# Cross-attention and a quantised feed-forward on one core: all attention operands as pairs of half-precision numbers with scales worked out on the chip

**Profiler page.** The page is one execution under the profiler, slowest core; times in us unless marked ns, Lnnn a source line. Parts: engine busy times, 40 slices in busy tenths (PEclk is TensorE's granted clock), DMA queues, the critical chain, the costliest instruction groups (busy, mean ns, idle before and its releaser), DMA issues.

```text
span 764.2 us, 15462 instructions
## 1 busy us (share of the span) xinstructions
PE 740.2 (97%) x5016; PEld 638.0 (83%) x5016; DVE 533.2 (70%) x1151; ACT 465.2 (61%) x1763; POOL 295.8 (39%) x442
## 2 busy tenths in 40 slices
PE   7799999999999999999999999999999999979997
PEld 6689888899998889999888899998889888755663
DVE  6877766666666666666666666666666889967984
ACT  5555565665565656555566565565655677755884
POOL 3654444434443443444344434443443344510200
PEclk9999999999999999999999999999999999989998
DMA  8453344333344433333444333344434355510011
GB/s 292 101 122 83 87 97 94 81 78 87 87 94 94 94 88 74 86 87 89 94 94 94 80 76 87 88 94 94 94 90 117 71 149 154 140 31 1 28 42 42
DMA packets 127667, 70.32 MB, mean 92 GB/s; under 512 B 107024, under 2 KB 113296, under 8 KB 127632
## 3 DMA queue, kind: packets, MB, share of 16 engines
q1 hardware_dynamic: 127632, 69.90, 38.0%
HBM read 42.60 MB, written 2.10 MB: 58 GB/s over the span
## 4 chain that ended last, share of the span: by engine, by line
PE 85%; DVE 6%; ACT 3%; DMA 2%; POOL 2%; issue 1%; SPq 1%; DVEq 0%; POOLq 0%; ACTq 0%
PE b_o L1100 8%; PE b_o L1102 7%; PE b_o L1101 7%; PE b_q L1100 7%; PE b_kv L1100 7%; PE b_kv L1101 7%; PE b_kv L1102 7%; PE b_q L1102 7%; PE b_q L1101 7%; PE b_pt L1152 4%; PE b_o L1264 2%; PE b_ot L1100 2%; PE b_s L1100 2%; PE b_ot L1101 2%; PE b_ot L1102 2%; PE b_s L1102 2%
## 5 line engine op out<-in xcount | busy, mean ns | idle before, releaser
L514 ACT ACTIVATE prob<-b_s,s_neg,wstat 128x128 f32<-128x128 f32 x256 | 113.8, 455 | 64.1 <-DVE s_neg L749 64.1
L1100 PE MATMUL b_kv<-w_parts,kvt_hi 128*128 (+1 forms) x512 | 149.7, 292 | 2.0 <-DVE kvt_lo L725 2.0
L1102 PE MATMUL b_kv<-w_parts,kvt_lo 128*128 (+1 forms) x512 | 144.5, 282 | 0.0
L1101 PE MATMUL b_kv<-w_parts,kvt_hi 128*128 (+1 forms) x512 | 144.4, 282 | 0.0
L418 POOL TENSOR_TENSOR qs<-qn,qs 128x512 f16<-128x512 f32 x64 | 76.9, 1202 | 173.4 <-DVE qs L743 173.4
L747 DVE TENSOR_REDUCE s_max<-b_s 128x4 f32<-128x512 f32 x64 | 44.1, 689 | 94.0 <-PE b_s L1102 94.0
L1100 PE MATMUL b_o<-w_parts,ot_hi 128*128 (+1 forms) x256 | 101.8, 398 | 6.8 <-DVE ot_lo L771 6.5
L1100 PE MATMUL b_q<-w_parts,kvt_hi 128*128 (+1 forms) x256 | 105.3, 411 | 0.2 <-DVE w_parts L697 0.2
L1102 PE MATMUL b_o<-w_parts,ot_lo 128*128 (+1 forms) x256 | 100.8, 394 | 0.0
L1101 PE MATMUL b_o<-w_parts,ot_hi 128*128 (+1 forms) x256 | 100.7, 393 | 0.0
L1102 PE MATMUL b_q<-w_parts,kvt_lo 128*128 (+1 forms) x256 | 100.4, 392 | 0.0
(11 more groups left out here) (139 smaller groups left out, 1825.2 us busy)
## 6 DMA issues: line engine op xcount, KB each, us to landing
raw<-w_attn SPq DMA_DIRECT2D x56, 320.0 KB, 3.4
raw<-w_ffn SPq DMA_DIRECT2D x48, 176.0 KB, 3.3
raw<-w_ffn SPq DMA_DIRECT2D x24, 352.0 KB, 3.9
w_raw<-w_attn SPq DMA_DIRECT2D x8, 320.0 KB, 6.0
acc<-x SPq DMA_DIRECT2D x8, 256.0 KB, 5.4
raw<-ctx_t SPq DMA_DIRECT2D x8, 256.0 KB, 4.4
qt<-qs SPq DMA_TRANSPOSE x128, 2.7
y<-res SPq DMA_DIRECT2D x8, 256.0 KB, 2.0
```

What stands on the lines that cost most here:

```text
L514: e = act.activation(prob[:, i, :], b_s[:, i * P:(i + 1) * P], ACT.Exp, bias=s_neg[:, i:i + 1], scale=s_scale, accum_out=p_sum[:, i:i + 1])
L1100: pe.matmul(dst, hi, rhi, start=first, stop=False)
L1101: pe.matmul(dst, hi, rlo, start=False, stop=False)
L1102: return pe.matmul(dst, lo, rhi, start=False, stop=last)
```

**Old kernel.**

- time, median of 3 runs: 765.59 us
- the profiled execution's own time: 765.98 us
- span of its profile: 764.2 us
- TensorE busy: 740.2 us (97%)
- TensorE weight loads busy (they overlap matmuls): 638.0 us (83%)
- VectorE busy: 533.2 us (70%)
- ScalarE busy: 465.2 us (61%)
- GpSimd busy: 295.8 us (39%)
- mean granted TensorE clock: 0.993
- packets of the hardware DMA queue: 127632, 69.90 MB, 38.0% of 16 engines
- TensorE's share of the chain that ended last: 85%

**Reference program.**

```python
# x [16, 64, 512], context [16, 64, 512], all float32
def xattn(latents, context, Wq, Wk, Wv, Wo, q_norm_w, k_norm_w):   # latents = layernorm(x)
    kv = concatenate([context, latents], axis=1)                   # 128 rows
    q = rms_norm(heads(latents @ Wq), q_norm_w)                    # 32 heads of 128
    k = rms_norm(heads(kv @ Wk), k_norm_w)                         # 8 heads of 128
    v = heads(kv @ Wv)
    scores = einsum('bhgqd,bhkd->bhgqk', q, k) / sqrt(128)
    return einsum('bhgqk,bhkd->bhgqd', softmax(scores), v) @ Wo
x = x + xattn(layernorm(x), context, ...)
x = x + bitlinear(silu(bitlinear(h, w_gate)) * bitlinear(h, w_up), w_down)   # h = layernorm(x), inner width 1376
```

**Change tried.** The float32r pairs become float16 pairs: weights `ws`, context and latents `kvt`, values, P and the attention output. So that half precision does not overflow or lose small numbers, each weight matrix of a round (K, V, Q, O) and each context tile gets a power of two. It is worked out on the chip: ScalarE sums squares while they lie in memory as loaded, TensorE adds them over the partitions by a product with ones, GpSimd takes the power -0.5, and VectorE keeps the exponent bits. The scales then go into the splits, into the small terms of the norms and into the last addition. The weights come in eight pieces a round, into a buffer for a whole round; up to two are split in a unit. P is scaled by 2^14, cast to float16 by VectorE, its low part made by GpSimd, and turned by one transposing DMA per unit (`turn_p`) in place of four TensorE transposes and two splits of the turned P. The latents of the first round are turned by DMA too. Probabilities times values of unit n - 3 move to the end of step n, the output product takes unit n - 4. The loops over rounds are written out. The drain at the end of attention is ordered anew, and the ternary weights have a place of their own.

```diff
+PIECES = ((0, 512, MAT_K), (512, 512, MAT_V),
+          (1024, 704, MAT_Q), (1728, 672, MAT_Q), (2400, 672, MAT_Q),
+          (3072, 704, MAT_O), (3776, 672, MAT_O), (4448, 672, MAT_O))
...
+def chain_in(n):
+
+    g, j = n // TILES + 1, n % TILES
+    if n == 1:
+        return 0, 2
+    if g < GROUPS and j == (6 if g == 1 else 4):
+        return g, 0
+    return None
...
+        kvt = sb("kvt", [P, 2, KC, TILES, 2 * P], F16)
+        ws = sb("ws", [P, 2, 2, WG], F16)
...
-        pt_hi = sb("pt_hi", [P, 2 * HPG * NQ], F32R)
-        pt_lo = sb("pt_lo", [P, 2 * HPG * NQ], F32R)
-        ot_hi = sb("ot_hi", [P, HPG * P], F32R)
-        ot_lo = sb("ot_lo", [P, HPG * P], F32R)
+        ps = sb("ps", [P, 2, 4 * P], F16)
+        pt = sb("pt", [P, 2, 2, 4, P], F16)
+        ot = sb("ot", [P, 2, HPG * P], F16)
...
+            def turn_lat(t):
+                sp.wait_ge(lat_hi_done, t + 1)
+                sp.wait_ge(lat_lo_done, t + 1)
+                sp.dma_start_transpose(lat_rows(t), xs[:, t % 2, :, :].rearrange("p a c -> p (a c)")).then_inc(lat_in[t % 2], 16)
...
+            def turn_p(n):
+
+                sp.wait_ge(ps_lo_done, n + 1)
+                need(sp, pv_mm, n - 1)
+                sp.dma_start_transpose(pt[:, n % 2, :, :, :].rearrange("p a i r -> p (a i) r"),
+                                       ps[:, :, :].rearrange("p a c -> p (a c)")).then_inc(pt_in[n % 2], 16)
...
+            for n in range(UNITS):
+                if n >= 3:
+                    turn_p(n - 3)
+                if n == UNITS - TILES:
+                    load_tern(range(4))
+                if n >= 1:
+                    turn_q(n - 1)
+                    for g, i in splits_in(n - 1):
+                        if 0 < g < GROUPS - 1:
+                            load_w(g + 1, i)
...
+            turn_p(UNITS - 3)
...
+            def w_power(g, part):
+
+                a, b = mats(g, part)
+                pool.wait_ge(w_norm_done, chain_no(g, part) + 1)
+                pool.tensor_tensor(w_pow[:, a:b], w_norm[:, a:b], half[:, a:b], ALU.pow).then_inc(w_pow_done, 1)
...
+            def low_p(n):
+                pool.wait_ge(ps_hi_done, n + 1)
+                pool.tensor_tensor(ps[:, 1, :], prob[:, :, :].rearrange("p i k -> p (i k)"), ps[:, 0, :],
+                                   ALU.subtract).then_inc(ps_lo_done, 1)
...
+            for n in range(1, UNITS + 2):
+                if n < UNITS + 1:
                     low_q(n - 1)
...
+                if n < UNITS and chain_in(n):
+                    w_power(*chain_in(n))
+                if n < UNITS:
+                    q_power(n)
+                if n + 2 < TILES:
+                    low_lat(n + 2)
+                if n + 3 < TILES:
+                    ln_power(n + 3, (n + 1) % 2)
+                if n >= 2:
+                    low_p(n - 2)
...
+            def w_squares(g, i):
+                act.wait_ge(w_in[i] if g else w0_in[i], 16 * g if g else 16)
+                if g == 1:
+                    act.wait_ge(w_sum_done, scaled(0, i))
+                elif g:
+                    act.wait_ge(w_sum_done, scaled(g - 1, i))
+                done = g * NP + i
+                need(act, w_sq_done, done - 2)
+                width = PIECES[i][1]
+                act.activation(w_junk[:, done % 3, 0:width], w_loaded(g, i), ACT.Square,
+                               accum_out=w_ss[:, i:i + 1]).then_inc(w_sq_done, 1)
+
+            def split_w(g, i):
+                act.wait_ge(w_s_done, scaled(g, i))
+                act.activation(w_piece(g, False, i), w_loaded(g, i), ACT.Copy, scale=scale_of(i)).then_inc(w_hi_done, 1)
...
-            def high_pt(n):
-                act.wait_ge(pt_mm, n + 1)
-                act.activation(pt_hi[:, :], b_pt[:, :], ACT.Copy).then_inc(pt_hi_done, 1)
...
+                if n < TILES:
+                    act.wait_ge(v_s_done, ctx_set(t) + 1)
+                for b in range(2):
+                    i = act.activation(v_hi[:, n % 4, b, :], b_kv[:, (2 * b + 1) * HD:(2 * b + 2) * HD], ACT.Copy,
+                                       scale=v_s[:, t, b:b + 1])
+                i.then_inc(v_hi_done, 1)
...
+            for n in range(TILES, UNITS):
+                high_ot(n - 4)
+                for g, i in stats_in(n):
+                    w_squares(g, i)
+                for g, i in splits_in(n):
+                    split_w(g, i)
+                if n < TILES + ABS_N:
+                    abs_sums(n - TILES)
+                tern(turns_of(n)[0:2])
+                squares_k_high_v(n)
+                x_work(n)
+                exps(n - 2)
+                squares_q(n)
+                tern(turns_of(n)[2:3])
...
+            def split_w(g, i):
+                dve.wait_ge(w_hi_done, g * NP + i + 1)
+                dve.scalar_tensor_tensor(out=w_piece(g, True, i), in0=w_loaded(g, i), scalar=scale_of(i),
+                                         in1=w_piece(g, False, i), op0=ALU.mult, op1=ALU.subtract).then_inc(w_lo_done, 1)
...
+            def w_sums(g, part):
+
+                a, b = pieces_of(g, part)
+                dve.wait_ge(w_sq_done, g * NP + b)
+                need(dve, w_stat_mm, chain_no(g, part))
+                dve.tensor_copy(w_sum[:, a:b], w_ss[:, a:b]).then_inc(w_sum_done, 1)
+
+            def w_norms(g, part):
+                a, b = mats(g, part)
+                dve.wait_ge(w_stat_mm, chain_no(g, part) + 1)
+                dve.tensor_scalar(w_norm[:, a:b], b_wstat[:, a:b], TOP ** -2, NORM_MIN, ALU.mult, ALU.max).then_inc(w_norm_done, 1)
+
+            def w_scales(g, part):
+
+                a, b = mats(g, part)
+                dve.wait_ge(w_pow_done, chain_no(g, part) + 1)
+                dve.tensor_scalar(w_s[:, a:b].bitcast(I32), w_pow[:, a:b].bitcast(I32), EXPONENT, None,
+                                  ALU.bitwise_and).then_inc(w_s_done, 1)
+
+            def w_epsilons(g, part):
+                a, b = mats(g, part)
+                dve.wait_ge(w_s_done, chain_no(g, part) + 1)
+                dve.tensor_scalar(w_se[:, a:b], w_s[:, a:b], EPS_ROOT, None, ALU.mult).then_inc(w_inv_done, 1)
+                dve.reciprocal(w_si[:, a:b], w_s[:, a:b]).then_inc(w_inv_done, 1)
+                dve.wait_ge(w_inv_done, 2 * chain_no(g, part) + 2)
+
+            def q_epsilons(g):
+                dve.tensor_scalar(q_eps[:, g % 2, :], lat_sq[:, :], w_se[:, MAT_Q:MAT_Q + 1], w_se[:, MAT_Q:MAT_Q + 1],
+                                  ALU.mult, ALU.mult).then_inc(q_eps_done, 1)
+
+            def k_epsilons(g, a, b):
+                dve.tensor_scalar(k_eps[:, g % 2, a:b, :], row_sq[:, a:b, :], w_se[:, MAT_K:MAT_K + 1], w_se[:, MAT_K:MAT_K + 1],
+                                  ALU.mult, ALU.mult).then_inc(k_eps_done, 1)
+
+            def o_scales(g, a, b):
+                dve.tensor_scalar(o_inv[:, g % 2, a:b], m_inv[:, a:b], w_si[:, MAT_V:MAT_V + 1], w_si[:, MAT_O:MAT_O + 1],
+                                  ALU.mult, ALU.mult).then_inc(o_inv_done, 1)
...
-            def low_pt(n):
-                dve.wait_ge(pt_hi_done, n + 1)
-                dve.tensor_tensor(pt_lo[:, :], b_pt[:, :], pt_hi[:, :].bitcast(F32), ALU.subtract).then_inc(pt_lo_done, 1)
...
             def low_ot(n):
                 dve.wait_ge(ot_hi_done, n + 1)
-                dve.tensor_tensor(ot_lo[:, :].rearrange("p (h b t) -> p b h t", b=2, h=HPG),
-                                  b_ot[:, :].rearrange("p (b h t) -> p b h t", b=2, h=HPG),
-                                  ot_hi[:, :].bitcast(F32).rearrange("p (h b t) -> p b h t", b=2, h=HPG),
-                                  ALU.subtract).then_inc(ot_lo_done, 1)
+                dve.scalar_tensor_tensor(out=ot[:, 1, :], in0=b_ot[:, :], scalar=1.0 / TOP, in1=ot[:, 0, :],
+                                         op0=ALU.mult, op1=ALU.subtract).then_inc(ot_lo_done, 1)
 
             def normalise(n):
                 dve.wait_ge(exp_done, n + 1)
                 dve.reciprocal(p_inv[:, :], p_sum[:, :]).then_inc(inv_done, 1)
                 dve.wait_ge(inv_done, n + 1)
-                dve.tensor_tensor(prob[:, :, :], prob[:, :, :],
-                                  p_inv[:, :].rearrange("p (i o) -> p i o", o=1).to_broadcast([P, 4, P]),
-                                  ALU.mult).then_inc(pn_done, 1)
-
-            def add_out(n, j):
+                dve.scalar_tensor_tensor(out=prob[:, :, :], in0=prob[:, :, :], scalar=TOP,
+                                         in1=p_inv[:, :].rearrange("p (i o) -> p i o", o=1).to_broadcast([P, 4, P]),
+                                         op0=ALU.mult, op1=ALU.mult).then_inc(pn_done, 1)
+                dve.wait_ge(pn_done, n + 1)
+                if n >= 1:
+                    dve.wait_ge(pt_in[(n - 1) % 2], 16 * ((n - 1) // 2 + 1))
+                dve.tensor_copy(ps[:, 0, :], prob[:, :, :].rearrange("p i k -> p (i k)")).then_inc(ps_hi_done, 1)
...
+            for n in range(TILES, UNITS):
+                chain = chain_in(n)
```

(199 more changed lines are left out.)

804 lines of the change are left out of this document (430 added, 374 removed).

**Forecast.** The prediction took TensorE to bound the attention, counted by the distance between matmul starts. From 765.6 us it took 60 for TensorE and added 15 for waits, 6 for the start and 3 for the last round: about 730 us, range 708 to 753.

**Effect.** The kernel now needs 5.1% less time.

| | before | after |
|---|---|---|
| time, median | 765.64 us (764.41 to 766.54, 4 runs) | 726.56 us (724.24 to 729.18, 4 runs) |
| ratio to before, 95% interval | | 0.9492 (0.9451 to 0.9532) |
| span of the profiled execution | 764.2 us | 722.5 us |

The change makes the kernel 39 us, or 5.1%, faster. The page of the profile after: busy times and their shares of the span, the 40 slices of TensorE and of its granted clock (18 us each), and the hardware DMA queue.

What follows compares the result with a forecast made beforehand.

Steps and rivals of the forecast that it cites:

- 60 us gained by TensorE: Attention: TensorE would need an estimated 9.2 us a unit, 1.0 us less, some 60 us in all.
- 0.6 us for matmuls in half precision: TensorE, each unit: the 54 wide matmuls would pay 4 ns each over their columns, together about 0.6 us less.
- 0.36 us for P's transposes: TensorE, each unit: the change takes out the four transposes of P, 0.36 us.
- Waits in the middle, 15 us: Attention: waits such as for P's way through a single buffer would take 0.25 us a unit off the gain, 15 us.
- P's turn for 5 us or more: Each unit: P's cast, low part and DMA of twice the key transpose's bytes, an estimated 5 us or more.
- The strongest way to a slower kernel: Loop: transposes queue, P lands late, VectorE holds units at 10.8 us, near 805 us in all; chance of slower 0.08.
- Start, 6 us: Start of the kernel: the chain of the scales would make it longer by an estimated 6 us.
- Last round, 3 us: Last round: with its ternary weights on VectorE and ScalarE, it would give up 3 us.

**Why the prediction was right, and which of its terms missed.**

I forecast 730 us (708 to 753), faster with a chance of 0.91; it is 726.56. The sum was 60 us gained by TensorE, less 15 for waits in the middle, 6 for the start and 3 for the last round. The sign and the main cause held. The amounts did not: the gain was 71 us and not 60, and the three losses were nothing, 23 us, and 5.5 us (10.4 in the last round, 4.9 back behind it). That the sum came out within 4 us is luck; the errors cancel.

Times within the kernel are read below from VectorE's marks: it writes the negated row maxima `s_neg` once a step, from step 2 on. "The mark of step 11" is the time of that instruction in step 11.

**The main cause: TensorE sets the rate of the attention, and its unit got 1.09 us shorter, 10.23 to 9.15 us over a round.** The forecast was 1.0 us, and the two parts were 0.6 us for matmuls in half precision and 0.36 us for P's transposes. Both were measured by themselves. With only the 4-byte pairs replaced by half-precision pairs, and no scales, the kernel before has a unit of 9.56 us and takes 726.2 us: the format gives 0.67 us a unit. With four float32 transposes of a constant put back into each of 48 units of the changed kernel, the unit is 9.57 us and the time 744.4 us: the transposes were worth 0.44 us a unit, more than the 0.36 us of the forecast. The forecast ended their price at the start of the first key matmul; that one starts 0.20 us ahead of the second where the next are 0.12 us apart, and these 0.08 us went with the transposes too. Both kinds of saving are seen only in distances between starts. A 512-column matmul starts 227 ns behind the last before and 216 ns after, one of 256 columns some 119 and 109 ns. The Trainium skill, page "TensorE: Matmul & The Clock Gate", section "Wait — 56ns, not 53.3ns?", gives columns over 2.4 GHz plus about 2.5 ns for matmuls back to back, so 215.7 ns for 512 and, by an estimate from it, 109 ns for 256; this trace agrees at 216 and 109 ns for half precision. The 4-byte rows paid about 14 and 12 ns over their columns.

**Waits in the middle, 15 us: missed.** I took P's turn for 5 us or more, since it moves twice the bytes of the keys' turn. It lands in 3.1 us (median), where the keys' lands in 3.5. Among VectorE's waits from 300 to 450 us none is for P's turn, and TensorE is busy for the whole of that stretch. Single units are 7.5 to 10.5 us apart in VectorE's marks, but over a round of eight that evens out to 73.2 us. The strongest way to a slower kernel that I named, transposes queueing until the loop is held at 10.8 us, needed that size and did not come about, with 59.7% of the DMA engines' time taken in place of 38.0%.

**Start, 6 us: right in size for the first keys, by luck, since its cause is the smaller part, and far too small for the round.** The first keys start at 15.99 us in place of 9.97. I named the chain of the scales. With constant scales the first keys still wait until 15.10 us, for the latents' turn by DMA, issued at 7.79 us among the loads. With the latents turned by TensorE and the scales kept they start at 16.30 us, with neither chain at 14.34 us. So the two chains together are 1.65 us of the 6.0. The other 4.4 us are by the trace VectorE's new order: it stands waiting until 9.85 us for the rows of the second tile, whose statistics it takes ahead of the first weight splits, and so the splits and the low parts that the first keys need come late. This was not tried in a run. Up to the mark of step 11, 23 us are lost against the rate of the middle. The scales account for 8.5 of them: with constants that mark comes at 130.5 us in place of 139.0, and the whole kernel takes 717.9 us. Up to 150 us TensorE waits 11.4 us for sums of squares that VectorE passes on; of these, the 4.2 us ahead of the first keys are for a sum that the first keys do not use and that only stands ahead of them in TensorE's program. Turning the latents by TensorE instead moves the mark by only 0.3 us, so their DMA turn costs next to nothing.

Another part is a heap of weight splits on VectorE. Two pieces are split in a unit at most only from the second round on; in the first, unit 7 has five by itself. In the changed kernel around 101 to 112 us:

```profile
101.50 4.83 DVE L857 SCALAR_TENSOR_TENSOR ws<-w_raw,w_s,ws 128x512 f16<-128x512 f32 x5
106.26 0.74 DVE L1012 SCALAR_TENSOR_TENSOR acc<-b_o,o_inv,acc 128x512 f32<-128x512 f32 x1
...
108.57 2.68 DVE L857 SCALAR_TENSOR_TENSOR ws<-w_raw,w_s,ws 128x704 f16<-128x704 f32 x2
111.17 0.68 DVE L967 TENSOR_REDUCE s_max<-b_s 128x4 f32<-128x512 f32 x1
```

Seven splits lie between two maxima, and the marks of steps 7 and 8 are 14.63 us apart (10.23 before). From step 7 to 11 the changed kernel needs 41.8 us where four units at 9.15 would take 36.6: 5.2 us. The same stretch costs 42.1 us with constant scales and 41.9 us with TensorE turning the latents besides, so neither of those is its cause; the splits themselves were not moved in a run. What is left of the 23 us, 9.5, lies in the start and in waits for VectorE and for P's first turns, and is not divided further.

**Last round, 3 us: missed.** The last nine steps take 91.5 us where they took 90.9, so all of the 9.8 us that the middle rate promised them is given up. VectorE is busy 72.2 of 80 us from 560 to 640 us: it casts and clips the ternary weights there and was already nearly full before (69.2 of 80 us at the same steps). In these nine steps TensorE waits 9.8 us, 8.9 of them for VectorE, which has yet to read queries out of their buffer (4.9) or to write the low part of the attention output (4.0); before it waited 2.5 us. With the format alone, which adds nothing to VectorE, they take 88.6 us: 2.4 of the 6.0 us that its rate promised, and the first five go at 10.3 us each and not at 9.56. That VectorE is the cause is read from these waits; no run took work from it there. Behind step 65 the changed kernel is 4.9 us faster, which I had not counted. The granted clock is 1.00 from 640 us on after, and 0.93 from 680 us on before. With the format alone, which keeps the old order of the drain, that stretch takes 81.8 us in place of 85.0, at a clock of 0.98. So 3.2 of the 4.9 us come without the new order, though how much of them is clock was not tried.

So 65 steps at 1.09 us would give 70.9 us. Of these, 23.2 go in start and first round, 10.4 in the last nine steps, and 4.9 come back at the end: 42.2, against 41.7 between the two profiled spans. A net forecast can be close for the wrong reasons, and the format alone brings as much as the whole change. Against the kernel with the format alone, the changed one is 18.3 us shorter from step 11 to 56, since P's transposes have left TensorE. It pays back 15.3 us up to step 11, of which the scales are 8.5, and 2.9 us in the last nine steps.

**What to carry to other kernels.**

Where TensorE is never idle, price an operand format by the distance between matmul starts, not by durations, and multiply it by the number of matmuls. Carry the price on past the last instruction that goes, to where the starts are evenly spaced again. Then ask what the filling of the pipeline costs: here a first round held back by the scales' serial chain and by VectorE took a third of the gain. Where several chains end within a microsecond of each other, removing one hardly moves the start: without the scales the first keys came 0.9 us earlier. From the traces, not from a run: in each engine's fixed order nothing that waits for a late load should stand ahead of what the first unit needs.

**What the runs showed of the hardware.**

From 300 to 450 us of the changed kernel a transposing DMA of 128 x 1024 half-precision values from on-chip memory landed in 3.1 us (median of 17), one of half that size in 3.5 us (median of 16). At the start, among the first loads, one of 128 x 1024 took 7.2 us in the run with constant scales.

A weight split on VectorE, which reads two operands in on-chip memory, and GpSimd's low part of the queries hold each other up. VectorE and GpSimd of the changed kernel, the same moment:

```profile
155.71 2.31 DVE L857 SCALAR_TENSOR_TENSOR ws<-w_raw,w_s,ws 128x512 f16<-128x512 f32 x2
```

```profile
146.64 1.16 POOL L539 TENSOR_TENSOR qs<-qn,qs 128x512 f16<-128x512 f32 x1 [1.84 <-DVE qs L963]
...
155.87 1.60 POOL L539 TENSOR_TENSOR qs<-qn,qs 128x512 f16<-128x512 f32 x1 [1.93 <-DVE qs L963]
```

GpSimd's instruction takes 1.16 us in a unit without splits and 1.60 us beside them. From 140 to 560 us, all 16 of them that overlap no split take 1.16 us, and 25 of the 30 that overlap one take 1.59 to 1.80 us. On VectorE, two splits of 512 columns take 2.31 us here and 1.42 us at 10.98 us in the run with constant scales and the latents turned by TensorE, where GpSimd has no such work. The Trainium skill, page "SBUF — State Buffer", section "Who interferes with whom", says that a VectorE instruction with two inputs in SBUF contends with a GpSimd instruction that reads SBUF and that one blocks the other; the longer times of both agree with it.

Behind the idle 4.2 us ahead of the first keys the granted clock read 0.51, the level of 1.2 GHz, and the matmuls of 256 columns started 0.21 us apart in place of 0.11. Nine matmuls of ones in that wait kept it at 0.99; the time, 724.5 us, is not told apart from the 726.6 us of the changed kernel.
